# Two-layer graph network on one core: the first 24 groups' rows gathered ahead, eight of them straight from x

## The chip, the cores and the metric

One core of one Trainium2 chip. The metric is the device time of a whole execution in microseconds (us); three runs of the kernel before gave 2159.96, 2161.72 and 2162.61, median 2161.72. Names: PE is TensorE, DVE is VectorE, ACT is ScalarE, POOL is GpSimd, SP is SyncE (here it only issues DMAs).

## The reference, cut to what matters

Nodes: N = 3125 with 64 features. Edges: E = 103125, sorted by their `dst`. Layer 0 is an edge network followed by a node network; layer 1 is a softmax-weighted aggregation over eight heads.

```python
h = relu(layernorm(x))                                   # layer 0
e1 = relu(concat([edge_attr, h[src], h[dst]]) @ We1 + be1)
e_new = relu(e1 @ We2 + be2) @ We3 + be3
agg = segment_sum(e_new, dst)
x = x + mlp3(concat([h, agg]))                           # Wn1, Wn2, Wn3
h = relu(layernorm(x))                                   # layer 1
q = softmax(h[src] @ u - h[dst] @ u + c)                 # 8 heads
x = x + sum_m segment_sum(q[:, m] * h[dst] * w, src) @ var_w[m] + b
```

Since `h[src] @ We1[64:128]` is the same for every edge with one `src`, the kernel before computes it per node (table A) and gathers the product.

## The kernel before, in words

**Tiles and groups.** 128 edges make a tile, TG = 3 tiles a group (384 edges), RB = 4 groups a turn. There are 269 groups, numbered g = RB*t + j, and 807 tiles. Buffers with the index j (X, XT, H1, OT, BW, HK, slot_s) are four deep.

**Preparation.** SP loads x, then src, dst and edge_weight, then 19 weights. DVE normalises x (`layer_norm`, L985 to L1001); PE turns the indices (L1499) and the normalised nodes (L1491); ACT copies those into hT. PE multiplies hT with w_ab, ACT copies the result into table A and table B (`tab_a`, `tab_b`, L790). In the meantime DVE finds the first node of each group's window (base_g, L1043) and decides by `flag` (L1069) whether the fast bodies may run; each engine reads the flag before it branches. SP writes table A to HBM (L468). DVE splits table B into three bfloat16 parts (L1084 and L1087), and SP writes them (L525, `tB3`). ACT makes integer keys and writes them (L819 to L821, semaphore `next_out`), and the pairs of key and weight (L822 to L828, `keys_out`). POOL first writes constants: the loop at L667 fills twelve tiles, among them hT's last row, sT, nT2's last row, KBT and X.

**The loop over groups in layer 0** is the same list of steps on each engine, shifted against one another by `back`, and `over_groups` runs it: turns 0 and 1 and the turns with node work are written out, the others are a hardware loop. For a group g:

- SP: edge attributes into X (`edge_rows`, L486), the group's dst into KBT (L502), the following keys into HK (L510) and table B's window into BW (L515).
- POOL (`gathers0w`, L674): three indirect DMAs, each 128 rows of table A, into the right half of X[j]. It waits for `slots_ready`, which ACT raises when it has copied the group's indices into slot_s (L831). ACT does that for group g + 4 right after it has copied the transposed X of group g (L836).
- PE: `turn_w` transposes X (L1562) once rows and edges are in, `layer1_w` (L1571, L1572), `layer2_w` (L1580), `segment_w` (L1590) of one, two and three groups earlier, with a filler matmul ahead of each (L1554).
- ACT: the copies out of PSUM (L836, L842, L847). DVE: the windows OT and OE, the key comparisons (L1167) and the sum into sT (L1161).

Node work of finished chunks is put between the turns. After the last group come the last node chunks, the neighbour lists (L743) and then layer 1, whose gathers (L682) start when all its tables are written.

**The order of SP before the loop**: table A, four times edges and dst, the parts of table B, a wait for that write and for all three key writes, then HK(0), BW(0), HK(1), BW(1) and so on.

Of the kernel before, what the change touches and what calls it, by code (L numbers as in the profile page):

```python
# [8 lines left out]
ALU = mybir.AluOpType  # L9
ACT = mybir.ActivationFunctionType  # L10
AX_X = mybir.AxisListType.X
# [43 lines left out]
NOC = -(-NB // OB)  # L55
EPS = 1e-5
# [10 lines left out]
def chunk_cols(c):  # L67
    return c * CW, min(NPAD, c * CW + CW)

# [5 lines left out]
def build_gnn(nc, a, out):  # L75
# [15 lines left out]
    with ExitStack() as ctx:  # L91
# [3 lines left out]
        def sem(name):  # L95
# [10 lines left out]
        w_ex = sb("w_ex", [128, D])  # L106
        w2 = sb("w2", [DC, D])
# [52 lines left out]
        st = sb("st", [P, 4, NB])  # L160
        hT = sb("hT", [DC, NPAD])
# [14 lines left out]
            "p (k c e) -> p k c e", k=2, e=P)  # L176
        rows = smf[:].rearrange("p (b f) -> p b f", b=NB)
# [45 lines left out]
        key_w = Zf[0:IC, 0:2 * NIC * P].rearrange("p (c e t) -> p c e t", e=P, t=2)  # L223
        key_raw = found[0:IC].rearrange("p n t -> p (n t)")[:, 0:NIC * P].rearrange("p (c e) -> p c e", e=P)
# [9 lines left out]
        idx_in = sem("idx_in")  # L234
# [40 lines left out]
        u_out, v_out, hv_out = sem("u_out"), sem("v_out"), sem("hv_out")  # L275
        b_split, b_out, u_split = sem("b_split"), sem("b_out"), sem("u_split")
# [40 lines left out]
        LN = ("mean", "xc", "sq", "var", "rstd", "relu")  # L317
        dv.add(("mean", ""), ("xc", ""), "rawf", *((n, "") for n in LN[2:]))
        for k in (2, 3, 0, 1):
            dv.add(("turned", k), ("turned_f", k))  # L320
        dv.add("neg_u", "w_ex", ("turned", 4), ("turned", 5))
# [3 lines left out]
        ac.add(("std", ""), *(("hT", c) for c in range(NCH)), *TABLES, "w3T", "w3n")  # L325
# [22 lines left out]
        def over_groups(eng, body, depth=DEPTH, still=(), between=lambda s: None):  # L348
            t = 0
            while t < TURNS - 1:  # L350
                if t < 2 or t in still:
# [59 lines left out]
        def landed(eng, counter, t, j, each, last, per=RB):  # L411

            eng.wait_ge(counter, 16 * (each * t + (last if is_last(t, j, per) else each)))
# [13 lines left out]
        CONSTS = 22  # L427
        WIN_SPAN = []
        WL = 19
# [5 lines left out]
        def _(sp):  # L435
            sp.dma_start(x[:, 0:NB - 1, :], a["x"][0:N - NREM, :].rearrange(nodes, p=P)).then_inc(x_in, 16)
            of_edges = ((rawi[:, 0], a["src"]), (rawi[:, 1], a["dst"]), (raw[:, 2], a["edge_weight"]))
            for to, of in of_edges:
                by_tile = of[0:ELAST].rearrange("(q c p) -> q c p", c=NIC, p=P)
                sp.dma_start(to[0:ICF], by_tile[0:ICF]).then_inc(idx_in, 16)  # L440
                sp.dma_start(to[ICF:IC], by_tile[ICF:IC]).then_inc(idx_in, 16)
            sp.wait_ge(pads_zero, 1)
            sp.dma_start(x[0:NREM, NB - 1, :], a["x"][N - NREM:N, :]).then_inc(x_in, 16)
            sp.wait_ge(pads_zero, 4)
            for to, of in ((src_i, a["src"]), (dst_i, a["dst"]), (wgt, a["edge_weight"])):
# [6 lines left out]
                (w_ab[D:DC, 0:D], a["L0_gnn_be1"].unsqueeze(0)),  # L452
# [13 lines left out]

            done_act(sp, TABLES[-1])
# [25 lines left out]
            with sp.If(flag_):  # L493
# [11 lines left out]
                def tables0w(t, j):  # L505
# [5 lines left out]
                                 ).then_inc(hk_load[j], 16)  # L511
                    done(sp, f_h1, t, j, RB)
# [4 lines left out]
                def rows0w(t, j):  # L517
                    if not (isinstance(t, int) and t == 0):
                        edges0w(t, j)
                    tables0w(t, j)  # L520
# [14 lines left out]
                over_groups(sp, lambda t, j: back(rows0w, t, j, 0), still=STORE_TURNS, between=stores_between)  # L535
# [1264 lines left out]
```

## Time and profile before

| what | us |
|---|---|
| median of three runs | 2161.72 |
| the profiled execution's own time | 2169.66 |
| its span, first to last instruction | 2167.8 |
| busy PE / DVE / ACT / POOL in the span | 1556.9 / 1239.7 / 958.5 / 1580.1 |
| mean granted TensorE clock | 0.719 |

The profiled execution is 7.94 us above the median of the runs that were timed. All times inside it are counted from the span's start. The clock column is the share of full speed that TensorE was granted, 1.0 or 0.5. An idle time in square brackets stands before the instruction of its line, with what ended it.

### The profile page before, as it was taken

What the parts mean: (1) busy time and instruction counts of PE and PEld (TensorE: products, weight loads), DVE (VectorE), ACT (ScalarE), POOL (GpSimd) and SP (SyncE); (2) the same over time, 40 slices, a digit from 0 to 9 for tenths busy, and PEclk for the clock granted to TensorE, in tenths of its full rate; (3) what the DMA queues carried; (4) which work ended last, traced back from release to release, by engine and by line L of the source; (5) the groups of instructions that cost most, each with busy time, mean ns of one, the idle gap of its engine ahead of it and who ended that gap; (6) DMA issues with size and microseconds to landing.
All of it is one profiled execution on the core that took longest, in us unless ns stands there. A gap on an engine that the chain in (4) does not pass through costs nothing.

```text
span 2167.8 us, 51725 instructions
## 1 busy us (share of the span) xinstructions
PE 1556.9 (72%) x9785; PEld 1076.0 (50%) x9785; DVE 1239.7 (57%) x5302; ACT 958.5 (44%) x3017; POOL 1580.1 (73%) x1670
## 2 busy tenths in 40 slices
PE   3599898899899998899955555555555555555555
PEld 3355565565555555556534444444444444444444
DVE  7244343434444444434436777777777777777776
ACT  1233343333333333333415555555555555555553
POOL 4577777767777777777757777777777777777774
PEclk7799999979999999989965555555555555555555
DMA  3544445435545445545534344444434444344442
GB/s 92 97 102 101 97 101 101 102 76 110 102 96 106 98 102 101 102 85 106 109 76 107 101 102 102 101 103 101 103 101 102 102 102 101 102 103 101 103 101 70
DMA packets 374487, 215.12 MB, mean 99 GB/s; under 512 B 305723, under 2 KB 347645, under 8 KB 374412
## 3 DMA queue, kind: packets, MB, share of 16 engines
q0 software_dynamic: 65280, 110.69, 22.9%
q1 hardware_dynamic: 308708, 102.32, 20.8%
q10 hardware_dynamic: 424, 1.24, 0.3%
q8 instruction: 31, 0.51, 0.1%
q14 instruction: 44, 0.36, 0.1%
HBM read 207.24 MB, written 6.80 MB: 99 GB/s over the span
## 4 chain that ended last, share of the span: by engine, by line
POOL 47%; issue 28%; PE 17%; DMA 4%; DVE 2%; POOLq 1%; ACT 1%; SPq 0%; ACTq 0%; DVEq 0%
POOL G L682 32%; POOL X L674 15%; PE bank L1571 4%; PE bank L1554 3%; DMA X<-table_src,slot_s 3%; PE bank L1580 3%; PE bank L1562 2%; PE bank L1590 1%; PE bank L1572 1%; DMA keys<-no_key_i 1%; POOLq L358 0%; DMA BW<-table_dst_parts 0%; PE bank L1647 0%; PE bank L1615 0%; PE bank L1609 0%
## 5 line engine op out<-in xcount | busy, mean ns | idle before, releaser
L674 POOL DMA_INDIRECT X<-table_src,slot_s x806 | 773.8, 960 | 295.0 <-issue 257.9
L682 POOL DMA_INDIRECT G<-table_node_and_list,slot_s x806 | 762.4, 946 | 252.5 <-issue 241.3
L1734 PE MATMUL bank<-Q,G 128*64 128x128 f32 x1614 | 410.7, 427 | 390.2 <-DVE Q L1405 390.2
L1734 PEld LDWEIGHTS bank<-Q,G 128*64 128x64 f32 x1614 | 310.0, 223 | 407.6 <-DVE Q L1405 264.2
L919 ACT ACTIVATE EX<-L,most 128x8 f32<-128x8 f32 x807 | 183.6, 290 | 425.1 <-DVE most L1376 425.1
L1554 PE MATMUL bank<-filler 128*128 128x384 bf16 x1076 | 364.6, 339 | 2.8 <-issue 2.3
L1161 DVE TENSOR_TENSOR sT<-sT,bank 65x16 f32 x269 | 45.2, 168 | 561.5 <-PE bank L1590 510.4
L836 ACT COPY XT<-bank 128x384 f32<-128x384 f32 x269 | 128.9, 479 | 330.1 <-PE bank L1562 320.1
L1571 PE MATMUL bank<-XT,w_ex 128*64 128x384 f32 x538 | 245.8, 540 | 21.2 <-DMA BW<-table_dst_parts 21.2
L1580 PEld LDWEIGHTS bank<-w,H 65*128 65x128 f32 x1614 | 226.8, 200 | 0.0
L842 ACT ACTIVATE H<-bank 64x384 f32<-64x384 f32 x269 | 130.2, 484 | 207.6 <-PE bank L1572 204.6
L1580 PE MATMUL bank<-w,H 65*128 65x64 f32 x1614 | 216.8, 272 | 0.0
L1562 PE MATMUL bank<-ident,X 128*128 128x128 f32 x807 | 143.2, 288 | 84.0 <-DMA X<-table_src,slot_s 83.0
L1356 DVE TENSOR_TENSOR EQW<-G,key_back 128x192 f32<-128x192 f32 x269 | 96.3, 358 | 166.6 <-DMA G<-table_node_and_list,slot_s 166.4
L931 ACT ACTIVATE OT<-OD,one_col 48x384 bf16<-48x384 f32 x269 | 165.4, 615 | 23.8
L925 ACT ACTIVATE OD<-KBT,base_p 48x384 f32<-48x384 int32 x269 | 165.1, 614 | 10.7 <-DMA KBT<-in_dst 10.7
L1167 DVE TENSOR_SCALAR same<-HK,key_own 128x64 bf16<-128x64 int32 x807 | 154.5, 252 | 22.9 <-DMA HK<-keys 22.7
L1745 PE MATMUL bank<-R,w_z 65*64 65x64 f32 x1088 | 133.7, 317 | 45.3 <-ACT R L937 45.3
L1554 PEld LDWEIGHTS bank<-filler 128*128 128x128 bf16 x1076 | 130.2, 121 | 64.7 <-issue 64.0
L1405 DVE TENSOR_TENSOR Q<-OE,EX 128x384 f32<-128x384 f32 x269 | 150.0, 558 | 17.8
L1366 DVE TENSOR_REDUCE found<-EQW 128x384 f32 (+1 forms) x269 | 148.8, 553 | 13.9
L1562 PEld LDWEIGHTS bank<-ident,X 128*128 128x128 f32 x807 | 96.9, 145 | 119.9 <-issue 93.1
(195 smaller groups left out, 1961.4 us busy)
## 6 DMA issues: line engine op xcount, KB each, us to landing
KBT<-in_dst SPq DMA_DIRECT2D x536, 72.0 KB
HK<-keys SPq DMA_DIRECT2D x269, 96.0 KB
X<-in_edge_attr SPq DMA_DIRECT2D x268, 96.0 KB
X<-table_src,slot_s POOLq DMA_INDIRECT x806
G<-table_node_and_list,slot_s POOLq DMA_INDIRECT x806
BW<-table_dst_parts SPq DMA_DIRECT2D x269, 6.0 KB
UW<-table_logit_src_parts SPq DMA_DIRECT2D x269, 0.8 KB, 1.8
table_node_and_list<-sm SPq DMA_DIRECT2D x2, 640.0 KB
```

Of the source, the lines that this page charges most:

```text
L674: pool.indirect_dma_start(X[:, j, q, D:2 * D], None, tA, bass.IndirectOffsetOnAxis(ap=slot_s[:, j, q:q + 1], axis=0)).then_inc(gat_a[0][j] ...
L682: pool.indirect_dma_start(G[:, j, q, :], None, tH, bass.IndirectOffsetOnAxis(ap=slot_s[:, j, q:q + 1], axis=0)).then_inc(g_gather[j], 16)
L919: last = act.activation(EX[:, j, q], L[:, j, q], ACT.Exp, bias=most[:, j, q:q + 1], scale=1.0)
L925: act.activation(OD[:], KBT[:, j, :], ACT.Abs, bias=base_p[:, bass.ds(RB * t + j, 1)], scale=-1.0).then_inc(u_D, 1)
L931: act.activation(OT[:, j, :], OD[:], ACT.Relu, bias=one_col[:, 0:1], scale=-1.0).then_inc(u_OT, 1)
L1167: last = dve.tensor_scalar(same[:, j % 2, q, :], HK[:, j, q, :], key_own[:, bass.ds((RB * t + j) * TG + q, 1)], None, ALU.is_equal)
L1405: dve.tensor_tensor(Q[:, j % 2], OE[:, j].unsqueeze(2).to_broadcast([P, TG, M, WG]), EX[:, j].unsqueeze(3).to_broadcast([P, TG, M, WG]), A ...
L1554: pe.matmul(to[:, 0:384], filler[:, 0:128], filler[:], start=True, stop=True)
L1562: last = pe.transpose(bank[j % 2][:, q * P:(q + 1) * P], X[0:P, j, q, :], ident[0:P, 0:P])
L1571: pe.matmul(bank[2 + j % 2][0:D, 0:GE], w_ex[:], XT[:, j, :], start=True, stop=False)
L1580: last = pe.matmul(bank[4 + j % 2][0:P, q * D:(q + 1) * D], H1[:, j, q * P:(q + 1) * P], w2[:], start=True, stop=True)
L1734: last = pe.matmul(bank[2 + j % 2][0:D, 0:WM], G[0:P, j, q, 0:D], Q[:, j % 2, q].rearrange("p m n -> p (m n)"), start=(q == 0), stop=(q == ...
```

## The change

RAW = 2 turns (8 groups, 24 tiles) gather rows of x itself by `src_i`, with no table, as soon as src has been turned; src is loaded and turned ahead of everything else. DVE normalises the gathered rows in two batches of 12 tiles, and `bring` puts relu times the inverse deviation into X. These groups are multiplied by `w_raw` (We1's first 128 rows) in place of `w_ex`. Turns 2 to 5 (16 groups, 48 tiles) gather table A into a buffer of their own (EA, in `smf`) by `src_i`, without slot_s, and `bring` copies them into X. From turn 6 on all is as before; the first `slots_w` is for turn 6. The bias be1 moves from table A to table B. Turns 0 to 5 are written out on every engine but POOL. ACT, not POOL, writes hT's last row, nT2's last row and sT; the fills of KBT and X go. The table B split is done in halves, ACT copying and DVE subtracting. The keys are made after the layer norm; SP writes them ahead of table A, ACT the two short tails; HK(0) to HK(3) are loaded before the wait for table B's write.

```diff
+EARLY = 6
+RAW = 2
+NE = EARLY * RB * TG
+NRAW = RAW * RB * TG
+BATCH = NRAW // 2
+        EA = smf[:, 0:(NE + TG) * D].rearrange("p (e f) -> p e f", f=D)
+        AFTER_RAW = 3 * NIC * P // D
...
-                if t < 2 or t in still:
+                if t < ahead or t in still:
...
+            sp.wait_ge(keys_split, 1)
+            sp.dma_start(tK[0:ELAST]..., key_int).then_inc(next_out, 16)
             done_act(sp, TABLES[-1])
             sp.dma_start(tA.rearrange(nodes, p=P), tab_a).then_inc(tA_out, 16)
...
-                sp.wait_ge(b_split, PARTS)
+                sp.wait_ge(b_split, 2 * PARTS)
                 sp.dma_start(tB3..., b_parts...).then_inc(b_out, 16)
+                sp.wait_ge(next_out, 48)
+                for j in range(RB):
+                    keys0w(0, j)
                 sp.wait_ge(b_out, 16)
-                sp.wait_ge(next_out, 48)
...
+            def early_row(e):
+                return EA[:, (e + AFTER_RAW) % (NE + TG), :]
+            done_dve(pool, ("turned", 1))
+            for e in range(NRAW):
+                pool.indirect_dma_start(early_row(e), None, a["x"],
+                                        bass.IndirectOffsetOnAxis(ap=src_i[:, e:e + 1], axis=0)
+                                        ).then_inc(raw_gat[e // BATCH], 16)
+            def gathers_early(g):
+                for e in range(TG * g, TG * g + TG):
+                    pool.indirect_dma_start(early_row(e), None, tA, ...src_i[:, e:e + 1]...
+                                            ).then_inc(early_gat[g // RB - RAW], 16)
             def gathers0w(t, j):
-                done(pool, slots_ready[0], t, j)
+                pool.wait_ge(slots_ready[0], RB * (t - EARLY) + j + 1)
...
-                over_groups(pool, lambda t, j: back(gathers0w, t, j, 0))
+                for g in range(RAW * RB, EARLY * RB):
+                    if TG * g + AFTER_RAW == NE + TG:
+                        pool.wait_ge(keys_split, 2)
+                        done_pe(pool, ("turn", 5))
+                    gathers_early(g)
+                over_groups(pool, gathers0w_in, begin=EARLY, ahead=0)
...
             with act.If(flag_):
+                for k in range(PARTS):
+                    for half in range(2):
+                        b = half_blocks(half)
+                        if k > 0:
+                            act.wait_ge(b_rest, 2 * k - 2 + half + 1)
+                        act.copy(b_parts[:, b, k, :], tab_b[:, b, :]).then_inc(b_split, 1)
                 edge_keys()
-                over_groups(act, body0w, STAGES, NODE_TURNS, nodes_between)
+                raw_std(1)
+                over_groups(act, body0w, STAGES, NODE_TURNS, nodes_between, ahead=EARLY)
...
+            def raw_sums(k):
+                t, e, xs = f"raw{k}", slice(k * BATCH, (k + 1) * BATCH), raw_rows(k)
+                dve.wait_ge(raw_gat[k], 16 * BATCH)
+                (reduce, subtract the mean, square, reduce: four operations of 128x768)
+            raw_sums(0)
             flag_ = load_flag(dve)
             with dve.If(flag_):
-                (three copies and two subtractions of 128x1600)
+                for k in range(PARTS - 1):
+                    for half in range(2):
+                        b = half_blocks(half)
+                        dve.wait_ge(b_split, 2 * k + half + 1)
+                        dve.tensor_tensor(tab_b[:, b, :], ..., ALU.subtract).then_inc(b_rest, 1)
+            raw_inverse(0)
+            raw_sums(1)
+            raw_inverse(1)
...
+            def bring(t, j):
+                g = RB * t + j
+                if g >= EARLY * RB:
+                    return
+                e0 = (TG * g + AFTER_RAW) % (NE + TG)
+                done(dve, f_T, t, j, RB)
+                if g < RAW * RB:
+                    done_dve(dve, ("rstd", f"raw{TG * g // BATCH}"))
+                    dve.scalar_tensor_tensor(out=X[0:P, j, :, D:2 * D], in0=EA[:, e0:e0 + TG, :], scalar=0.0,
+                                             in1=st_raw[:, 3, ...], op0=ALU.max, op1=ALU.mult).then_inc(f_bring, 1)
+                else:
+                    dve.wait_ge(early_gat[g // RB - RAW], 16 * RB * TG)
+                    dve.tensor_copy(X[0:P, j, :, D:2 * D], EA[:, e0:e0 + TG, :]).then_inc(f_bring, 1)
...
             def body0w(t, j):
+                if isinstance(t, int):
+                    back(bring, t, j, -1)
...
-                landed(pe, gat_a[0][j], t, j, TG, QREM)
+                if isinstance(t, int) and t < EARLY:
+                    done(pe, f_bring, t, j)
+                else:
+                    landed(pe, gat_a[0][j], t - EARLY, j, TG, QREM, at=t)
...
-                pe.matmul(bank[2 + j % 2][0:D, 0:GE], w_ex[:], XT[:, j, :], start=True, stop=False)
+                first = w_raw if isinstance(t, int) and t < RAW else w_ex
+                pe.matmul(bank[2 + j % 2][0:D, 0:GE], first[:], XT[:, j, :], start=True, stop=False)
```

## Rows read from the trace of the kernel before

**Rows 1.** Page, costliest groups: count, busy us, mean ns, then idle before and its releaser.
```profile
L674 POOL DMA_INDIRECT X<-table_src,slot_s x806 | 773.8, 960 | 295.0 <-issue 257.9
```

**Rows 2.** Timeline of GpSimd in three stretches: start us, duration us, operation, idle before it.
```profile
8.25 2.77 POOL L667 MEMSET sT<- 65x3200 f32 x1
...
17.91 1.39 POOL L667 MEMSET X<- 128x1536 f32 x1
46.15 2.20 POOL L674 DMA_INDIRECT X<-table_src,slot_s  x1 [26.85 <-issue]
...
83.79 0.94 POOL L674 DMA_INDIRECT X<-table_src,slot_s  x1 [13.37 <-ACT slot_s L831]
...
151.82 0.94 POOL L674 DMA_INDIRECT X<-table_src,slot_s  x1 [0.30 <-issue]
...
1087.10 0.94 POOL L674 DMA_INDIRECT X<-table_src,slot_s  x1 [0.30 <-issue]
```

**Rows 3.** Waits of GpSimd from 100 to 1090 us (waited for: us in total, times, longest).
```profile
POOL X L674 <- ACT slot_s L831: 23.1, 44, 4.3
```

**Rows 4.** Timeline of TensorE in the preparation, at the first bodies and in a low-clock stretch.
```profile
16.47 4.26 PE L1499 MATMUL bank<-ident,sm 115*128 115x115 f32 x21 [16.47 <-DVE sm L1018]
...
79.35 1.51 PE L1571 MATMUL bank<-XT,w_ex 128*64 128x384 f32 x2 [21.16 <-DMA BW<-table_dst_parts]
...
81.55 0.84 PE L1562 MATMUL bank<-ident,X 128*128 128x128 f32 x3
...
87.80 0.49 PE L1562 MATMUL bank<-ident,X 128*128 128x128 f32 x3
...
453.96 0.85 PE L1562 MATMUL bank<-ident,X 128*128 128x128 f32 x3
...
459.68 0.85 PE L1562 MATMUL bank<-ident,X 128*128 128x128 f32 x3
```

**Rows 5.** Waits of the SyncE queue from 0 to 120 us.
```profile
SPq L508 <- DMA keys<-no_key_i: 19.0, 1, 19.0
```

**Rows 6.** Timeline of the SyncE queue (DMA issues) from 0 to 86 us.
```profile
39.16 0.39 SPq L468 DMA_DIRECT2D table_src<-ab  x1
...
49.26 0.39 SPq L525 DMA_DIRECT2D table_dst_parts<-G  x1
...
69.93 0.35 SPq L515 DMA_DIRECT2D BW<-table_dst_parts  x1
```

**Rows 7.** DMA from 0 to 12 us: GB/s in 40 slices of 0.3 us.
```profile
GB/s 0 0 0 0 0 0 68 176 210 238 277 288 290 275 225 218 242 260 252 236 239 227 275 275 239 239 299 251 287 239 251 278 197 166 109 47 62 14 10 23
```

**Rows 8.** Timeline of VectorE from 0 to 86 us.
```profile
11.64 1.82 DVE L987 TENSOR_REDUCE st<-x 128x25 f32<-128x1600 f32 x1 [8.89 <-DMA x<-in_x]
...
15.24 1.08 DVE L1018 CAST sm<-ab 115x1792 f32<-115x1792 int32 x1
...
20.77 1.82 DVE L999 SCALAR_TENSOR_TENSOR h<-h,st 128x1600 f32<-128x1600 f32 x1
22.51 0.98 DVE L1033 CAST dst_i<-bank 128x460 int32<-128x460 f32 x1
...
37.36 1.07 DVE L1072 SCALAR_TENSOR_TENSOR found<-sm 115x896 f32<-115x896 f32 x1
...
47.41 1.82 DVE L1084 CAST G<-ab 128x1600 bf16<-128x1600 f32 x1
...
55.03 1.16 DVE L1147 TENSOR_SCALAR OT<-KBT,base_p 48x384 bf16<-48x384 int32 x3 [1.74 <-issue]
```

**Rows 9.** Timeline of ScalarE from 0 to 86 us.
```profile
54.07 0.94 ACT L817 CAST h<-found 115x896 int32<-115x896 f32 x1 [1.45 <-issue]
```

**Rows 10.** DMA from 0 to 100 us: issues, KB each, median us to landing.
```profile
table_dst_parts<-G SPq DMA_DIRECT2D x1, 1200.0 KB, 6.3
```

**Rows 11.** Windows: length, busy us (x) by engine; granted TensorE clock, DMA share, GB/s.
```profile
66.00:68.00 2.00, 0.00 (x0) 0.00 (x0) 0.00 (x0) 0.00 (x0) 1.61 (x2) 0.50 0.43 41
...
80.00:100.00 20.00, 20.00 (x129) 12.06 (x128) 6.72 (x34) 8.78 (x25) 12.46 (x13) 0.93 0.46 94
```

More of the change, by code:

```diff
@@ L68, in chunk_cols, with half_blocks @@
     return c * CW, min(NPAD, c * CW + CW)
+def half_blocks(half):
+    return slice(half * (NB // 2), NB if half else NB // 2)
 def out_blocks(c):
@@ L233, in build_gnn @@
         weights_in = sem("weights_in")
-        idx_in = sem("idx_in")
+        src_in, idx_in = sem("src_in"), sem("idx_in")
+        rows_const = sem("rows_const")
+        raw_gat = [sem(f"raw_gather{k}") for k in range(2)]
+        early_gat = [sem(f"early_gather{k}") for k in range(EARLY - RAW)]
+        f_bring = sem("f_bring")
         x_in = sem("x_in")
@@ L324, in build_gnn @@
         TABLES = [("ab", c) for c in range(NCH)]
-        ac.add(("std", ""), *(("hT", c) for c in range(NCH)), *TABLES, "w3T", "w3n")
+        ac.add(("std", ""), *(("hT", c) for c in range(NCH)), *TABLES, "w3T", "w3n", ("std", "raw0"), ("std", "raw1"))
         for c in range(NCH):
@@ L409, in is_last, with landed @@
             return isinstance(t, int) and per * t + j == NG - 1
-        def landed(eng, counter, t, j, each, last, per=RB):
-            eng.wait_ge(counter, 16 * (each * t + (last if is_last(t, j, per) else each)))
+        def landed(eng, counter, t, j, each, last, per=RB, at=None):
+            eng.wait_ge(counter, 16 * (each * t + (last if is_last(t if at is None else at, j, per) else each)))
         def load_flag(eng):
@@ L533, in stores_between @@
                             node_rows(c)
-                over_groups(sp, lambda t, j: back(rows0w, t, j, 0), still=STORE_TURNS, between=stores_between)
+                over_groups(sp, lambda t, j: back(rows0w, t, j, 0), still=STORE_TURNS, between=stores_between, ahead=EARLY)
             with sp.Else():
@@ L774, in slots @@
                 act.copy(slot_d[:, j, :], dst_i[:, bass.ds(g * TG, TG)]).then_inc((slots_ready[0], slots_g)[l], 1)
+            act.wait_ge(win_dve, 4)
+            for to in (hT[D:DC, :], nT2[D:DC, :]):
+                act.activation(to, ones[D:DC, 0:1].to_broadcast([1, NPAD]), ACT.Copy).then_inc(rows_const, 1)
+            act.activation(sT[:], ones[0:DC, 0:1].to_broadcast([DC, NPAD]), ACT.Copy, scale=0.0).then_inc(rows_const, 1)
             norm_std("", 0, NB)
@@ L780, in _ @@
                 act.copy(hT[0:D, lo:hi], bank[c % 2][0:D, 0:hi - lo]).then_inc(act_step, 1)
-            done_dve(act, ("turned_f", 1))
-            act.wait_ge(const_ready, CONSTS)
-            for j in range(RB):
-                act.copy(slot_s[0:P, j, :], src_i[:, j * TG:(j + 1) * TG]).then_inc(slots_ready[0], 1)
             for c in range(NCH):
                 b = chunk_blocks(c)
+                if c == 2:
+                    act.wait_ge(keys_ready, 1)
+                    act.copy(key_int, key_raw).then_inc(keys_split, 1)
                 done_pe(act, ("ab", c))
@@ L1033, in turned @@
                 step(dve.tensor_copy(by_turn((src_i, dst_i, wgt)[what]), of))
-                if what < 2:
-                    step(dve.tensor_copy(by_turn((src_f, dst_f)[what]), of))
-            for k in (2, 3, 0, 1):
-                turned(k)
+                if what == 1:
+                    step(dve.tensor_copy(by_turn(dst_f), of))
+            dve.wait_ge(src_in, 2 * 16)
+            step(dve.tensor_copy(raw[:, 0], rawi[:, 0]))
+            for k in (0, 1):
+                turned(k)
+            dve.wait_ge(x_in, 32)
+            layer_norm("", 0, NB, h[:], raw_floats)
+            dve.scalar_tensor_tensor(out=key_raw, in0=raw[:, 1], scalar=KEY, in1=raw[:, 0], op0=ALU.mult,
+                                     op1=ALU.add).then_inc(keys_ready, 1)
+            for k in (2, 3):
+                turned(k)
+            done_dve(dve, ("turned", 1))
+            dve.tensor_copy(src_f[:, 0:NT - 1], src_i[:, 0:NT - 1])
             dve.tensor_copy(src_f[0:EREM, NT - 1:NT], src_i[0:EREM, NT - 1:NT])
@@ L1069, in _ @@
             dve.tensor_copy(flag_i[:, 0:1], flag[:, 1:2]).then_inc(flag_ready, 1)
-            dve.scalar_tensor_tensor(out=key_raw, in0=raw[:, 1], scalar=KEY, in1=raw[:, 0], op0=ALU.mult,
-                                     op1=ALU.add).then_inc(keys_ready, 1)
             last_tile = slice(NT - 1, NT)
@@ L1287, in _ @@
             with dve.If(flag_):
-                over_groups(dve, body0w, STAGES, NODE_TURNS, nodes_between)
+                bring(0, 0)
+                over_groups(dve, body0w, STAGES, NODE_TURNS, nodes_between, ahead=EARLY)
                 dve.wait_ge(f_acc, NG)
@@ L1682, in _ @@
             with pe.If(flag_):
[L1683 removed]
+                over_groups(pe, body0w, STAGES, NODE_TURNS, nodes_between, ahead=EARLY)
             with pe.Else():
```

123 lines of the change are left out of this document (78 added, 45 removed).

## The prediction

> **What bounds the kernel now.** I read the page's costliest groups first, then GpSimd's timeline, then its waits, then who ended the long idle times of the preparation. The page shows 806 gathers of 960 ns with idle time of `issue` before them [rows 1]; the timeline shows what that means: in the steady part the gathers stand 1.25 us apart (0.94 busy, 0.30 idle), three to a group, so a group costs GpSimd 3.75 us. Gather 72 (counted from 0, the first of group 24) starts at 151.82, the last of the 806 at 1087.10 [rows 2]: 733 steps in 935.3 us, 1.276 each. It waits for slot_s 44 times, 23.1 us in all and 4.3 at the longest [rows 3]; 0.30 of each is the idle that every gather has, so about 10 us are real. TensorE at full clock is the faster of the two: its transposes of groups 2 and 4 are at 81.55 and 87.80, 3.1 us a group [rows 4]. So GpSimd's pace carries layer 0, and a gather that starts earlier there moves everything behind it.
>
> Two things hold the start back. Table A is issued at 39.16 [rows 6] and the first gather starts at 46.15; after 18 gathers GpSimd is idle 13.37 us until 83.79 [rows 2], because slot_s of group 6 follows the transpose of group 2, and TensorE stood 21.16 us before layer1(0) at 79.35 for BW(0) [rows 4]. BW(0) is issued at 69.93 [rows 6], behind 19.0 us of SyncE waiting for the key writes [rows 5]. The number that decides is T, the start of layer1(0): 79.35 now.
>
> **What the first gather after the change can do.** Group 24 is the first with slot_s; its slot follows the transpose of group 20. From T to the transpose of group 2 are 2.20 us, from that transpose to the released gather of group 6 2.24 (81.55 to 83.79), and 18 groups lie between 2 and 20: gather 72 starts at T + 2.2 + 2.24 + 18 x 3.1 = T + 60.2 [rows 2, 4]. With T unchanged that is 139.6 in place of 151.82: 12.2 us are won by the buffer alone, since TensorE does the early groups at 3.1 us and not at GpSimd's 3.75. The rest is what T wins.
>
> **The change part by part, towards T.**
>
> Loads. Data flows at about 250 GB/s from 1.8 us on [rows 7]. src (402 KB) takes 1.6 us, x behind it (781 KB) 3.1 us: src in at about 4, x at 8; x now is there at 11.64 [rows 8], its last piece queued behind all indices. The cast of src is half of 1.08, its seven transposes a third of 4.26 [rows 4, 8], the two copies out 0.98 and about 0.8 [rows 8]: DVE ends with them at 8, just as x arrives. The layer norm starts 3.6 earlier and is 0.5 shorter (src's cast is out of it): 4.1 us. key_raw (1.07) now stands behind it, but the four copies dropped or moved pay for that, and node transposes cover both.
>
> Constants. GpSimd's fills of 2.77 (three) and of 1.39 (two, one of them 17.91's) leave it, 11 us [rows 2]; ScalarE takes three of them while it waits for the layer norm, so they cost nothing. GpSimd is free at about 8 and starts the raw gathers at 8.5: 24 x 1.25 = 30, done at 38.5, landed at 41.
>
> To the flag. The chain from layer norm to flag is unchanged, ahead of key_raw's present start (37.36 [rows 8]): 33.3 in place of 37.4. Then three tiny key operations (0.4) and four new ones of 768 columns. A full row of 1600 took 1.82 and 896 took 1.07 [rows 8], so 0.93 each, 3.7 together: 37.4. Its input landed at 26. ScalarE: square root 0.35, two key issues 0.7, flag 1.5: 40.0.
>
> Split of table B. Now five passes of 1.82 on DVE [rows 8], issued at 49.26 [rows 6]. After: six half copies on ScalarE (115x896 took 0.94 [rows 9], so 0.87 for 800) and four half subtractions of 0.93 on DVE, interleaved: about 6.0. Issue at 46.0, 3.2 earlier. The write takes 6.3 [rows 10]; the 805 KB of key pairs now leave ScalarE at 49, and at 250 GB/s two such transfers in one another's way add 1 to 3: landed at 53.5. HK loads are issued in the meantime. BW(0) is issued at 54 and lands 2 to 9.4 us later (9.4 is 69.93 to 79.35): 56 to 63.4.
>
> DVE's own chain. Inverse, second batch (3.7) to 48.7; square root and inverse to 49.5; weights and two copies 2.1; key_own and key_back 2.0; entry into the bodies 1.7 (the idle of 55.03 [rows 8]); `bring` between 0.22 (192 of 1600 columns at 1.82) and 0.6, I take 0.3; then the transpose 0.87 and a copy 0.5: 57.5.
>
> The larger of the two ends decides; I take T = 60, bounds 57.5 and 64.
>
> Beside the path. The early table gathers start at about 41.5 (46.15, less the 4.4 by which table A's write comes sooner) and need 48 x 1.25 = 60 us: landed at 104. `bring` of group 20, which waits for all twelve gathers of its turn, stands at T + 2.2 + 17 x 3.1 = 115: 11 us to spare. GpSimd then idles until 120, so 24 more groups of buffer are not 24 groups won. The wait for keys_split in front of group 11 ends at 47.6, its gather is due at 53. `bring` is one step ahead of the transpose, and DVE is busy 6.72 of 20 us at 3.1 us a group [rows 11], so it is hidden; without that cover it would cost 24 x 0.3 = 7.
>
> **Sum.** Gather 72 at 60 + 60.2 = 120.2, not 151.82: 31.6 us earlier. What follows runs at GpSimd's pace as before, and layer 1 starts from layer 0's end. The profiled execution would take 2169.66 - 31.6 = 2138.1; against the median that is 2161.72 - 31.6 = 2130.
>
> **Two places where a slower start may hide.** The stretch from 66 to 68 moved 41 GB/s at a DMA share of 0.43 with nothing but gathers and key pairs under way [rows 11]. It follows the key tail, 85 pieces of 4 bytes (L820); after the change such a stretch would come at about 41, and again with the 8-byte pieces behind the key pairs at 57 to 61, where it can hold BW. It is inside the bounds of T.
>
> The gather at 46.15 took 2.20 and not 0.94; DVE passes lay beside it (one of 1.82 at 47.41) [rows 2, 8]. The Trainium skill (SBUF — State Buffer, section SBUF: two separate sides) says that GpSimd cannot write descriptors while a two-port DVE operation, such as an fp32 copy within SBUF, holds the port they share. By that rule the raw gathers, laid beside the layer norm, would be slowed.
>
> **Rivals.**
> 1. DVE slows the raw gathers. For it: that one row of 2.20; against it: nearly all gathers beside DVE work are 0.94. If half of 24 pay 1.26, the second batch lands at 56 and T = 56 + 3.7 + 8.8 = 68.5: 23 us, 2139. If all pay, T is 83.6 and 8 us are left, 2154.
> 2. The bodies start no earlier, as the DMA queues hold BW until 79: 12.2 us, 2149.5.
> 3. The lead is partly given back. TensorE's clock falls elsewhere once all is shifted, and the real waits of 10 us [rows 3] double: 2140.
> 4. The same in the other direction, the 10 us of real waits do not come: 2120.
> 5. Slower than before: the clock stays at half through the early bodies. It is 0.50 before 80 us, and the mean of 0.93 from 80 to 100 [rows 11] shows it rising only when the bodies run. At half clock a group takes 5.72 (453.96 to 459.68 [rows 4]), 2.6 more; 22 groups cost 57.6, gather 72 is at 178, and the time is 2188. It decides from 12 groups on. Against it: the fillers stay, and the rise came within a few groups of 79.35.
>
> **How the numbers follow.** Forecast 0.60 (its own range 2125 to 2137), rival 1 0.11, rival 2 0.08, rival 3 0.09, rival 4 0.08, rival 5 0.04. The range 2119 to 2150 leaves out rival 5 and the far end of rival 1. About 0.2% (4.3 us) is what a measurement can tell from no change. Slower by more than that is rival 5 and a little unknown, 0.05; within it 0.02; faster 0.93.
>
> **What would show it.** Gathers of x from about 8.5 us on, 1.25 apart; the layer norm's first reduce near 8; table B's write issued near 46; layer1(0) near 60; GpSimd idle some 18 us before the first gather with slot_s at about 120; TensorE's transposes 3.1 us apart from group 2 to 20. Wrong if T stays above 70, if the early groups take over 3.5 us each, or if the last gather is not near 1055.

## The result, and the profile after

The changed kernel takes 2140.36 us (median of seven runs, 2138.55 to 2152.39) beside 2161.72 for the kernel before in the same seven rounds: ratio 0.9911, interval 0.9896 to 0.9926. It is faster by 21.4 us. The forecast was 2130, a gain of 31.6; the time lies inside the range 2119 to 2150 and outside the forecast's own 2125 to 2137. The two profiled executions took 2169.66 and 2146.33, 23.3 apart. A second set of four runs of the same changed kernel, on another chip, had a median of 2136.6 (2135.68 to 2140.36), 26.5 below the kernel before there (2163.13); so the gain can be told to 21 to 27 us and no closer.

GpSimd's timeline after, in three stretches (start us, duration us, operation, idle time before it and what ended it):

```profile
8.94 1.10 POOL L704 DMA_INDIRECT sm<-in_x,src_i  x1 [1.55 <-DVE src_i L1103]
10.34 0.95 POOL L704 DMA_INDIRECT sm<-in_x,src_i  x1 [0.30 <-issue]
...
51.17 0.95 POOL L710 DMA_INDIRECT sm<-table_src,src_i  x1 [8.09 <-issue]
...
127.91 1.08 POOL L718 DMA_INDIRECT X<-table_src,slot_s  x1 [14.98 <-ACT slot_s L894]
...
1063.86 0.95 POOL L718 DMA_INDIRECT X<-table_src,slot_s  x1 [0.30 <-issue]
...
1111.30 0.95 POOL L729 DMA_INDIRECT G<-table_node_and_list,slot_s  x1 [7.21 <-DMA table_node_and_list<-sm]
```

The first gather of x stands at 8.94 (forecast 8.5). The first gather of table A comes 8.09 after the last raw one. Gather 72 is at 127.91, where it was at 151.82 [rows 2]: 23.9 earlier. The last gather of layer 0 is at 1063.86, from 1087.10 [rows 2]: 23.2 earlier. That is the 23.3 by which the two profiled executions differ: between these two nothing was lost or won behind gather 72. That they agree so closely is partly luck. In the profile of the repeated run (below) gather 72 is at 128.58 and the last gather at 1056.99, 30.1 earlier than before; the part behind gather 72 scatters by 7 us and more, with no edit to explain it. What the change does is to be read from the first 128 us.

TensorE's timeline after, same columns:

```profile
61.30 0.87 PE L1687 MATMUL bank<-ident,X 128*128 128x128 f32 x3 [20.97 <-DVE X L1243]
...
67.29 1.51 PE L1697 MATMUL bank<-XT,w_raw 128*64 128x384 f32 x2 [3.85 <-issue]
```

67.29 is T, the start of layer1(0), 79.35 before [rows 4] and 60 in the forecast. Gather 72 stands 60.6 behind it (forecast 60.2). So the gain at gather 72 is 12.1 from T and 12.2 from the buffer (79.35 + 60.2 = 139.6 in place of 151.82), less 0.4. What is missing is in T: 7.3 us.

The SyncE queue after (issues, x4 is four together):

```profile
36.82 0.39 SPq L494 DMA_DIRECT2D table_src<-ab  x1
...
47.82 0.39 SPq L555 DMA_DIRECT2D table_dst_parts<-G  x1
48.77 8.66 SPq L536 DMA_DIRECT2D HK<-keys  x4
59.18 5.18 SPq L544 DMA_DIRECT2D BW<-table_dst_parts  x4
```

VectorE after, same columns, and its waits from 38 to 68 us (waited for: us in total, times, longest):

```profile
5.21 0.67 DVE L1108 CAST sm<-ab 115x896 f32<-115x896 int32 x1 [2.44 <-DMA ab<-in_src]
...
9.69 1.82 DVE L1059 TENSOR_REDUCE st<-x 128x25 f32<-128x1600 f32 x1 [1.04 <-DMA x<-in_x]
11.54 1.82 DVE L1061 SCALAR_TENSOR_TENSOR h<-st,x 128x1600 f32<-128x1600 f32 x1
...
23.98 0.57 DVE L1118 CAST src_f<-src_i 128x805 f32<-128x805 int32 x1
...
43.01 3.87 DVE L1186 TENSOR_TENSOR ab<-ab,G 128x768 f32<-128x768 f32 x4 [3.77 <-ACT G L956]
...
50.30 0.95 DVE L1165 TENSOR_REDUCE st_raw<-sm 128x12 f32<-128x768 f32 x1 [3.28 <-DMA sm<-in_x,src_i]
...
60.80 0.63 DVE L1243 SCALAR_TENSOR_TENSOR X<-sm,st_raw 128x192 f32<-128x192 f32 x2 [2.04 <-issue]
...
DVE st_raw L1165 <- DMA sm<-in_x,src_i: 3.3, 1, 3.3
```

The DMA view of the same profile from 30 to 80 us has the time from issue to landing (KB, us) of the two tables' writes:

```profile
table_dst_parts<-G SPq DMA_DIRECT2D x1, 1200.0 KB, 9.1
table_src<-ab SPq DMA_DIRECT2D x1, 800.0 KB, 12.1
```

Here the 7.3 us can be followed. Table B's write is issued at 47.82, not 46.0 (1.8 late), and lands 9.1 later at 56.9, where the forecast gave it 7.5 (1.6). The four HK loads hold SyncE's queue from 48.77 to 57.43, where four issues of 0.4 would take 1.6 (one at 65.48 takes 0.38); of this only the 0.5 behind the landing counts. From there SyncE needs 1.75 to the issue of BW(0) at 59.18, most of it to read where the window begins (kernel L543), where the forecast had 0.5 (1.3). So BW(0) is issued 5.2 late; layer1(0) starts 8.1 later, where the forecast had 6 (2.1). Beside this path VectorE waits 3.28 for the second batch of raw rows and starts it at 50.30; the forecast had it landed at 41. DMA windows after (stretch, length, busy us (x) of the engines, granted clock, DMA share, GB/s) show two stretches in which much is busy and little moves:

```profile
42.00:48.00 6.00, 0.00 (x0) 0.00 (x0) 3.98 (x5) 5.25 (x7) 0.95 (x1) 0.50 0.89 116
61.00:66.00 5.00, 2.15 (x8) 1.43 (x8) 3.70 (x15) 0.96 (x2) 3.78 (x5) 0.50 0.59 64
```

The DMA engines are busy (shares of 0.89 and 0.59) and move 116 and 64 GB/s. Before, the stretch from 66 to 68 was of that kind [rows 11]. Both come after a small write of ScalarE: the key tail of 85 pieces of 4 bytes (issued at 39.28), and the pairs' tail of 85 pieces of 8 bytes (50.13). Whether they come from it is what the experiments ask.

### The profile page after: what moved, and what is told of

Read it like the earlier page. It is cut to its first block, busy times and chain, and to the rows that moved or that the text cites. A ratio compares the mean times of both kernels' runs of the same rounds, so it can differ in the third digit from the quotient of the medians.

```text
span 2144.6 us, 51346 instructions
## 1 busy us (share of the span) xinstructions
PE 1575.0 (73%) x9785; PEld 1092.5 (51%) x9785; DVE 1247.5 (58%) x5335; ACT 971.2 (45%) x3005; POOL 1576.4 (74%) x1665
## 4 chain that ended last, share of the span: by engine, by line
POOL 41%; PE 27%; issue 23%; DMA 6%; DVE 1%; ACT 1%; POOLq 1%; SPq 0%; ACTq 0%; DVEq 0%
POOL G L729 32%; POOL X L718 9%; PE bank L1697 6%; PE bank L1676 6%; PE bank L1706 5%; DMA X<-table_src,slot_s 4%; PE bank L1687 3%; PE bank L1716 2%; PE bank L1698 2%; DMA HK<-keys 1%; DMA keys<-no_key_i 0%; PE bank L1735 0%; POOLq L379 0%; PE bank L1773 0%; DMA x<-in_x 0%
## 5 line engine op out<-in xcount | busy, mean ns | idle before, releaser
L718 POOL DMA_INDIRECT X<-table_src,slot_s x734 | 704.4, 960 | 247.5 <-issue 204.9
L1676 PE MATMUL bank<-filler 128*128 128x384 bf16 x1076 | 372.5, 346 | 2.6 <-ACT st_raw L859 2.4
L1706 PEld LDWEIGHTS bank<-w,H 65*128 65x128 f32 x1614 | 233.6, 205 | 0.0
L1706 PE MATMUL bank<-w,H 65*128 65x64 f32 x1614 | 223.0, 277 | 0.0
L1687 PEld LDWEIGHTS bank<-ident,X 128*128 128x128 f32 x807 | 103.7, 148 | 98.2 <-issue 76.8
```

The lines of the kernel that those rows point to most:

```text
L718: pool.indirect_dma_start(X[:, j, q, D:2 * D], None, tA, bass.IndirectOffsetOnAxis(ap=slot_s[:, j, q:q + 1], axis=0)).then_inc(gat_a[0][j] ...
L1676: pe.matmul(to[:, 0:384], filler[:, 0:128], filler[:], start=True, stop=True)
L1687: last = pe.transpose(bank[j % 2][:, q * P:(q + 1) * P], X[0:P, j, q, :], ident[0:P, 0:P])
L1706: last = pe.matmul(bank[4 + j % 2][0:P, q * D:(q + 1) * D], H1[:, j, q * P:(q + 1) * P], w2[:], start=True, stop=True)
```

## The experiments

Theory A: the two small-piece writes slow other DMAs, and so hold the second raw batch, the HK queue and table B's write. Theory B: the order of SyncE does it, four HK loads queued ahead of BW. (In each expectation A and B are the two outcomes that this run was to decide between, which are not always these two.) Of each kernel T, gather 72 and the last gather of layer 0 are compared, beside the time. The kernel before, run with each of the three series, took 2162.09, 2163.12 and 2163.13.

### The small pieces as one row

```diff
-act.dma_start(tK[ELAST:E].rearrange("(p c) -> p c", c=1), key_rem_i[0:EREM])
+act.dma_start(tK[ELAST:E].unsqueeze(0), row_ki[:])         # 340 B, made in one partition
...
-act.dma_start(tE[2*ELAST:2*E].rearrange("(p t) -> p t", t=2), key_rem[0:EREM])
+act.dma_start(tE[2*ELAST:2*E].unsqueeze(0), row_kw[:]...)  # 680 B
```

Both writes (rows_both), and the 4-byte one alone (rows_key_only):

> The changed kernel with both key tails (85 keys, and 85 pairs of key and weight) made a second time in one partition and written as one row of 340 and one of 680 bytes, in place of 85 pieces of 4 and 85 pieces of 8 bytes. Theory A (the small pieces hold up every other DMA): the write of table A (issued 36.8) is seen by GpSimd at 44 and not at 51.2, the wait for the last key write (8.8 us) falls to about 3, the second batch of raw rows is in before DVE asks for it (idle 3.3 us goes), BW(0) lands within 3 us of its issue; layer1(0) at 61 (59 to 63) and not 67.3, gather 72 at about 121.6, time 6 us below the changed kernel: 2134. Theory B (the queues are simply full of SyncE's edge, dst and table loads): the same number of bytes and nearly the same pieces, so layer1(0) stays within 1.5 us of 67.3 and the time within 2 us of 2140.

> As the run before it, but only the tail of the keys (4-byte pieces) is a row; the 85 pairs stay pieces of 8 bytes. Theory A: the slow stretch from 42 to 48 us goes, the one from 62 to 66 stays and holds BW(0): table A seen at 44, layer1(0) at 65, time 2138. Theory B: as the changed kernel, 2140.

Measured: 2136.03 (0.9878, 0.9861 to 0.9894) and 2136.57 (0.989, 0.9872 to 0.9908). T is 64.78 and 65.19, gather 72 at 125.26 and 124.86. VectorE's wait ahead of the second batch is gone (it starts at 47.08 and 46.34), and table B's write lands sooner. Its line in rows_key_only:

```profile
table_dst_parts<-G SPq DMA_DIRECT2D x1, 1200.0 KB, 6.5
```

It is 6.5 in rows_both too. The seven profiles of the changed kernel and its variants that write the 4-byte pieces have 9.1, 9.3 and five times 16.9 to 17.9; the five that write a row in their place have 6.4 or 6.5. So the 4-byte tail holds the raw rows and table B's write; the 8-byte tail shows nothing more. It can hold table A's write as well: that took 12.1 to 12.6 in three of the seven and 5.7 to 5.9 in the other four, 5.5 or 5.6 with a row. (The first table gather is at 44.08 and 42.96, not 51.17, but also at 43.65 in the repeated run with the pieces, so this alone shows nothing.) The four HK issues still take 8.7.

For T, which theory A had at 61 in rows_both, this edit alone is not enough. It fell by 2.1 to 2.5, and it was 64.92 to 68.13 in the five profiles with raw rows and neither this edit nor the next one. The times, too, are no better than the 2136.6 of the changed kernel's second set.

The same edit in the kernel before:

> The kernel before with the same two rows in place of the small pieces. Theory A: SyncE's wait for the last key write, which ended at 68.7, ends at about 61, and BW(0) needs 3 us and not 9.3: layer1(0) at 66 to 68 and not 79.35, the whole of it passed on to the end: 2149 to 2151. Theory B: within 2 us of 2161.7.

Measured: 2153.46 (0.9963, 0.9946 to 0.9979). SyncE's wait for the key writes is 11.3 in place of 19.0 [rows 5], layer1(0) at 69.74 in place of 79.35, gather 72 at 142.11. Theory A had 66 to 68 for layer1(0): BW(0) needed 5.5 from its issue at 64.23, not 3. Table B's write, which goes out ahead of the pieces here, lands as fast as before (6.4 and 6.3); what the pieces delayed is the keys' own landing. So they had a cost before the change too, about 8 us of the time. One of its six executions took 4131.81. It is in the median of 2153.46 and not in the ratio; the other five took 2148.36 to 2155.98, median 2151.29. No trace of it was kept, so what it ran and why stays open. The later kernels write tail and end marks as one row.

### HK behind BW

```diff
-                sp.wait_ge(next_out, 48)
-                for j in range(RB):
-                    keys0w(0, j)
                 sp.wait_ge(b_out, 16)
+                for j in range(RB):
+                    windows0w(0, j)
+                sp.wait_ge(next_out, 48)
+                for j in range(RB):
+                    keys0w(0, j)
```

Alone (bw_first), and with both tails as rows, each written together with its end marks (rows_bw_first):

> The changed kernel with SyncE's order at the start turned: after table B's write has landed BW(0) to BW(3) are issued first, then HK(0) to HK(3), which the change put ahead of that wait. Theory A (the four HK issues hold the queue for 8.7 us, since table B's 3200 pieces fill it, and BW(0), issued at 59.2 and not at 54, waits behind them): BW(0) issued at 54 to 55, layer1(0) at 61 to 63.5 and not 67.3, all of it passed on: 2135. Theory B (BW(0) is late because of the 8-byte pieces from 61 to 66 alone): layer1(0) no more than 1.5 us earlier, time within 2 of 2140.

> Both: BW ahead of HK, and the key tails as rows, each now in one piece with the end marks behind it (two DMAs fewer). Theory A: the two causes add up, layer1(0) is held by DVE's own chain only: 60 (59 to 61.5), which is the value of the forecast; gather 72 at 120.5, time 2131 to 2133. Theory B (one of them alone does it): no earlier than the better of the two alone, 64.8.

Measured: 2141.13 (0.9898, 0.9878 to 0.9919) and 2132.21 (0.9853, 0.9836 to 0.9869). The waits of the SyncE queue of bw_first from 0 to 120 us, and of its issues the last of table B and the first of BW:

```profile
SPq L542 <- DMA table_dst_parts<-G: 16.5, 1, 16.5
...
47.58 0.39 SPq L555 DMA_DIRECT2D table_dst_parts<-G  x1
65.28 4.29 SPq L544 DMA_DIRECT2D BW<-table_dst_parts  x4
```

And of rows_bw_first, with the start of layer1(0):

```profile
SPq L549 <- DMA table_dst_parts<-G: 6.0, 1, 6.0
...
46.95 0.39 SPq L562 DMA_DIRECT2D table_dst_parts<-G  x1
55.10 5.64 SPq L551 DMA_DIRECT2D BW<-table_dst_parts  x4
60.86 2.00 SPq L543 DMA_DIRECT2D HK<-keys  x4
...
60.66 1.51 PE L1709 MATMUL bank<-XT,w_raw 128*64 128x384 f32 x2 [1.13 <-issue]
```

Table B's write from issue to landing, in bw_first and in rows_bw_first:

```profile
table_dst_parts<-G SPq DMA_DIRECT2D x1, 1200.0 KB, 16.9
...
table_dst_parts<-G SPq DMA_DIRECT2D x1, 1200.0 KB, 6.4
```

These two times are the key to the case. With nothing queued between, the write issued at 47.58 lands 16.9 later, BW(0) goes out at 65.28, and so putting BW first wins nothing (T 67.01; theory A had 61 to 63.5). With the tails as rows as well, it lands after 6.4 and BW(0) goes out at 55.10, 1.7 behind the landing; layer1(0) is at 60.66, and the four HK issues behind BW take 2.00 and not 8.66. Two gates stood in the way: the landing of table B's write, and the queue that four HK loads hold. In rows_both the write landed at 54.4, and the queue was free at 57.2, 2.8 later; in bw_first the queue was free, and the write landed at 64.5. Only both edits bring T to 60.7, gather 72 to 120.69 and the forecast's numbers; the two kernels of the last section have them as well, with T at 61.65 and 61.81. That rows_bw_first also has two DMAs fewer than rows_both is not tried by itself, but little is left for it: of the 4.1 us between their T, 1.0 is the earlier issue of table B's write and 2.8 the queue. In the time rows_bw_first is 8.9 us below bw_first of the same series, and their intervals are apart. The expectation that VectorE's chain alone would hold layer1(0) then is not borne out: group 0 was turned and copied by 58.8 (the copy is ScalarE's), and TensorE still stood idle 1.13. It waits there for nothing but this copy, OT and BW(0), and OT was made by 57.9; so BW(0), 5.6 after its issue, is still the last.

### Twice as many small pieces

```diff
+act.dma_start(tJ[0:EREM].rearrange("(p c) -> p c", c=1), key_rem_i[0:EREM])      # spare memory
+act.dma_start(tJ2[0:2*EREM].rearrange("(p t) -> p t", t=2), key_rem[0:EREM])
```

Both are waited for with the others (next_out and keys_out 64 in place of 48). Beside it, on the same chip, the changed kernel again:

> The changed kernel with each of the two writes in small pieces (85 of 4 bytes, 85 of 8 bytes) made once more, to spare memory, and waited for like the others: 170 pieces, 1 KB more. Theory A (small pieces hold up the other DMAs): the last key write lands 5 us or more later than 48.8, layer1(0) at 71 or later, time 4 us or more above the changed kernel. Theory B: 1 KB is nothing, within 1.5 us of it.

> The changed kernel once more, unedited, beside these three. If the profiles of the first job and of the changed kernel are typical, layer1(0) is at 65 to 68; the first gather of table A, at 51.2 in its first profile and at 43.3 to 44.0 in three kernels with the same pieces, falls on either side. Time 2138 to 2142.

Measured: 2140.49 (0.9904, 0.9879 to 0.9929) and 2136.6 (0.9883, 0.9858 to 0.9908). T is 67.53 and 67.82, gather 72 at 128.29 and 128.58, VectorE's wait 3.75 and 4.50, table B's write landed after 17.3 and 17.6. Theory A had a T of 71 or more. In this form it falls: the delay doesn't grow with the number of pieces. The repeated run came out 1.4 below its expected 2138. The Trainium skill (DMA: Bandwidth & Descriptors, section Specifications) says that transfers below 512 B are done as read-modify-write; if each of the 85 pieces cost such a step and this were the delay, twice the pieces would cost twice, and this run does not show that. That the 4-byte pieces are in it stands (VectorE waited 1.86 to 4.50 for the second batch in all six profiles with raw rows that write them, and not at all in the five that write a row; the landings of table B's write part in the same way). How such a write delays others by 3 to 11 us, and why by so different amounts in runs of one kernel, stays open. So does whether it is the size of the pieces or their spread over 85 partitions, which the row changes together.

### What the raw rows and the buffer are worth

RAW = 0: all 24 early groups gather table A, and the two batches of VectorE go (no_raw). Then the early turns as 4 and as 10 in place of 6:

```diff
-EARLY = 6
+EARLY = 10
...
+                    if TG * g >= RING:                 # the buffer holds 25 groups: used as a ring
+                        pool.wait_ge(f_bring, g - RING // TG + 1)
```

> The changed kernel without rows straight from x: all 24 early groups gather table A, no batches on DVE. Theory A (GpSimd's stream counts): 72 gathers at 1.25 us from 51.2 on end at 141.2 and not at 112.9; the first bring waits for 12 of them, layer1(0) at about 70; gather 72 at 141, 13 us later than now: 2153. Rival (the two batches on DVE, 7.6 us, take back what the early rows give): layer1(0) earlier than 67.3 and time within 3 us of 2140.

> The changed kernel with 16 groups in the buffer. Theory A: gather 48 at layer1(0) + 4.6 + 10 x 3.09 = 102.9, gather 72 30 us later at 133 and not 127.9; time 5 us above the changed kernel: 2145. Rival (the size of the buffer does not matter): within 2 us of 2140.

> The changed kernel with 40 groups, not 24, gathered into the buffer, which is used as a ring of 25 groups. GpSimd stood idle 15.0 us before gather 72, waiting for slot_s. Theory A (each further group in the buffer turns 3.75 us of GpSimd's pace into 3.1 of TensorE's, until GpSimd has no idle time left): gather 120 at layer1(0) + 4.6 + 34 x 3.09 = 177 and not 188, time 11 us below the changed kernel: 2129. Rival (TensorE is the bound anyway and its stretches of low clock eat the lead): within 3 us of 2140.

Measured: no_raw 2155.98 (0.9974, 0.9958 to 0.999), early4 2142.58 (0.9915, 0.9884 to 0.9946), early10 2128.64 (0.9836, 0.9818 to 0.9854). GpSimd's first table gather and first gather by slot_s in no_raw:

```profile
50.30 1.10 POOL L710 DMA_INDIRECT sm<-table_src,src_i  x1 [42.91 <-issue]
...
144.87 0.94 POOL L718 DMA_INDIRECT X<-table_src,slot_s  x1 [4.01 <-ACT slot_s L894]
```

T is 69.13, hardly worse, but 72 gathers now stand behind table A: 50.30 + 72 x 1.25 = 140.3, and gather 72 comes at 144.87 with 4.01 idle before it. The raw rows are worth 17 us at this point and 15 to 19 of the time, because GpSimd, idle otherwise until table A is written, does a third of the early gathers in that time; the expectation had 13. Its rival, that VectorE's two batches take the gain back, fell, as T is no earlier without them. Table A's write took 12.2 to land here, as in the changed kernel's first profile (12.1); where it lands after 5.7, the early stream starts 7 earlier, and the raw rows are worth less at this point: an estimate is 10, the 17 less those 7. Without them the change was worth 6.

The same lines of early4 and early10 (the first gather by slot_s, which is gather 48 and gather 120):

```profile
101.05 1.07 POOL L719 DMA_INDIRECT X<-table_src,slot_s  x1 [25.75 <-ACT slot_s L899]
```

```profile
177.68 1.07 POOL L719 DMA_INDIRECT X<-table_src,slot_s  x1 [9.98 <-ACT slot_s L899]
```

GpSimd is idle 25.75, 22.32 (repeated run; 14.98 in the first, whose table A was late) and 9.98 us before it. That idle time is lead not used: more early groups turn it into gathers. From 6 to 10 turns gather 120 moves from 188.64 and 188.82 to 177.68 (expected: 188 to 177), and the last gather from 1056.99 (the repeated run) to 1046.02. From 4 to 6 turns gather 72 moves from 131.52 to 127.91 and 128.58, but the times don't part: early4's ratio is that of the changed kernel's first set (0.9911), and its interval overlaps that of the second (0.9858 to 0.9908).

### Everything together

Rows, BW first, and 10 or 12 early turns:

> BW ahead of HK, the key tails as rows, and 40 groups in the buffer. Theory A: layer1(0) at 60.7, gather 120 at 60.7 + 4.6 + 34 x 3.09 = 170.4 (GpSimd's own stream from 44.2 would reach it at 164.2), 18 us earlier than in the changed kernel: 2122. Rival (the two gains overlap, or low clock eats the lead): not below the 2128.6 of the 40 groups alone by more than 2.

> The same with 48 groups in the buffer. Theory A: GpSimd's stream reaches gather 144 at 194.2, its slot_s would be ready at 60.7 + 4.6 + 42 x 3.09 = 195.1, so its idle time is gone; the wait of bring for all twelve gathers of turn 11 (landed at 197, wanted at 193) costs about 3. 1 to 3 us better than 40 groups: 2119 to 2121. Rival (no idle time was left to win): equal to 40 groups within 1.5.

Measured: 2120.03 (2118.38 to 2124.01; 0.9801, 0.9778 to 0.9824) and 2125.1 (2118.78 to 2127.95; 0.9831, 0.9806 to 0.9856). GpSimd in best10:

```profile
43.93 1.70 POOL L720 DMA_INDIRECT sm<-table_src,src_i  x1 [2.48 <-issue]
...
172.85 1.09 POOL L728 DMA_INDIRECT X<-table_src,slot_s  x1 [4.48 <-ACT slot_s L906]
...
1042.96 0.94 POOL L728 DMA_INDIRECT X<-table_src,slot_s  x1 [0.30 <-issue]
...
1090.61 0.95 POOL L739 DMA_INDIRECT G<-table_node_and_list,slot_s  x1 [7.20 <-DMA table_node_and_list<-sm]
```

T is 61.65 and the idle time before the first gather by slot_s is down to 4.48. best10 beats both kernels, by 43 and by 17 to 20 us. With 12 turns the last gather comes at 1040.01, another 2.9 earlier, but the median is not lower, and above the expected 2119 to 2121; the spreads overlap, and which of the two is better is open.

## Why the prediction was right, and where not

The measured time lies inside the range and not in the forecast's own 2125 to 2137. Part of that is luck: 2139 and 2140 are also the numbers of rivals 1 and 3, whose mechanisms were not what made it. The buffer's half of the gain came as worked out; the other half, T, did not.

**What bounds layer 0: right.** GpSimd's pace passes a change at gather 72 on to the last gather, 928 to 936 later in the table, whatever its start. The last column is the time that table B's write took from issue to landing.

| kernel | T | gather 72 | gather 72 less T | last gather | median | table B's write |
|---|---|---|---|---|---|---|
| before | 79.35 | 151.82 | 72.5 | 1087.10 | 2161.7 | 6.3 |
| after | 67.29 | 127.91 | 60.6 | 1063.86 | 2140.4 | 9.1 |
| after, again | 67.82 | 128.58 | 60.8 | 1056.99 | 2136.6 | 17.6 |
| pieces_double | 67.53 | 128.29 | 60.8 | 1057.25 | 2140.5 | 17.3 |
| bw_first | 67.01 | 127.55 | 60.5 | 1059.96 | 2141.1 | 16.9 |
| rows_key_only | 65.19 | 124.86 | 59.7 | 1052.78 | 2136.6 | 6.5 |
| rows_both | 64.78 | 125.26 | 60.5 | 1054.73 | 2136.0 | 6.5 |
| rows_bw_first | 60.66 | 120.69 | 60.0 | 1049.60 | 2132.2 | 6.4 |
| no_raw | 69.13 | 144.87 | 75.7 | 1073.01 | 2156.0 | 17.5 |

**T + 60.2: right** within 0.6 in each kernel with six early turns and raw rows. TensorE's early groups are 3.09 apart (forecast 3.1), and `bring` (0.34 to 0.36 for each, forecast 0.3) costs nothing on the path.

**T = 60: wrong, outside its bounds of 57.5 to 64.** It is 67.29. By the steps of the prediction:

- Loads: the layer norm starts at 9.69 for 8, as x landed 1.7 later. Table B's write goes out 1.8 late, at 47.82 for 46.0.
- "Landed at 53.5", table B's write, 7.5 us after its issue: this is the term that was mis-sized, by 1.6 in the changed kernel's first profile and by 10.1 in its second (17.6). With the 4-byte tail as a row it lands 6.4 or 6.5 after its issue, at 53.3 to 54.4, which is the forecast's value.
- "HK loads are issued in the meantime", priced at nothing: 8.66 us of queue, 11.40 in the repeated run, behind which BW stands. On the path this cost 0.5 in the first profile and nothing in the second, as the write landed at 56.9 and 64.9. It costs 2.8 as soon as the write is fast (rows_both), and with BW first the four take 2.00.
- "BW(0) is issued at 54", 0.5 behind the landing: 1.7 to 1.8, as SyncE first reads where the window begins.
- "Lands 2 to 9.4 us later", taken as 6: 8.1 in the first profile and 2.1 in the second. The sooner BW(0) went out, the longer it took: in the kernels with raw rows 1.7 to 2.2 where it was issued behind 65, 5.6 to 8.1 where it was issued at 55 to 59. So T came out alike in both profiles.
- The second raw batch "landed at 41": it came at 50.3. The gathers ended at 43.1 for 38.5, 4.6 late, and their landing took 7.2 and not 2.5. The first batch was in before VectorE asked for it (35.33); when it landed is not seen.
- VectorE's own chain: its steps in the prediction add up to 57.0, with `bring` at 55.3. `bring` came at 60.80, since the second batch began 5.3 late, and the first turned group was copied by 62.7. BW(0) was the later one, by 4.6.

The prediction named the slow stretches, put them at 41 and at 57 to 61, and then let them be "inside the bounds of T". The first came at 42 to 48. The bounds were too narrow: a row with 41 GB/s at a share of 0.43 [rows 11], and 19.0 us of waiting for the key writes [rows 5], were what a wider bound had to be made from. The sign "the last gather near 1055" is met in the repeated run (1056.99) and missed by 8 in the first profile (1063.86).

**GpSimd idle 18 before gather 72:** 14.98, and 22.32 in the repeated run. The early table gathers began at 51.17, not 41.5, so they used up more of the time, and at 43.65 in the repeated run; T came later by 7.3 and gave some back.

**Rival 1** (VectorE slows the raw gathers) came to 4 us in size and to nothing on the path. The 24 gathers took 34.1 and not 30. GpSimd in the stretch beside the layer norm:

```profile
11.60 2.59 POOL L704 DMA_INDIRECT sm<-in_x,src_i  x1 [0.31 <-issue]
14.49 2.09 POOL L704 DMA_INDIRECT sm<-in_x,src_i  x1 [0.30 <-issue]
16.89 0.95 POOL L704 DMA_INDIRECT sm<-in_x,src_i  x1 [0.30 <-issue]
...
19.39 1.60 POOL L704 DMA_INDIRECT sm<-in_x,src_i  x1 [0.30 <-issue]
...
23.80 0.95 POOL L704 DMA_INDIRECT sm<-in_x,src_i  x1 [0.30 <-issue]
...
28.80 1.67 POOL L704 DMA_INDIRECT sm<-in_x,src_i  x1 [0.30 <-issue]
```

VectorE beside them, with the operation at 11.54 shown above:

```profile
13.94 1.82 DVE L1065 TENSOR_TENSOR ab<-h 128x1600 f32<-128x1600 f32 x1
...
18.35 1.82 DVE L1071 SCALAR_TENSOR_TENSOR h<-h,st 128x1600 f32<-128x1600 f32 x1
...
28.65 1.00 DVE L1130 TENSOR_TENSOR rel_g<-dst_f,base_g 128x807 f32<-128x807 f32 x1
```

Four of them took 2.59, 2.09, 1.60 and 1.67. Each began while VectorE ran an operation with two SBUF inputs (11.54, 13.94, 18.35, 28.65), and each ended 0.82 or 0.83 behind the end of that operation. The one at 23.80 took 0.95 beside the fast cast at 23.98 (805 columns in 0.57), but it had begun before the cast. The Trainium skill (SBUF — State Buffer, section SBUF: two separate sides) says that the port pair which both engines share is taken for a whole instruction, by a VectorE operation in a two-port mode, such as a fast copy within SBUF, or by one with two SBUF inputs against a GpSimd operation that reads SBUF. The gathers read their indices there. By that rule the trace agrees for the second kind; the first kind, which the prediction named, is not shown here, as no gather began within a fast cast or copy.

**Rivals 2 and 5** did not come: T moved by 12, and the clock of the early bodies rose to full about 5 us after T. **Rival 3**, lead given back by low clock: not by 10 us. Summed over 20 us windows from 100 to 1080, the granted clock was at half for 164 us after and for 99 before, and yet the last gather kept 23.2 of 23.9. The waits for slot_s from 129 to 1070 us are 27.6 in 62 times, some 9 of it real as before [rows 3]; so **rival 4** did not come either.

Two profiled executions of the changed kernel have T and gather 72 within 0.7 of each other and the last gather 6.9 apart (935.9 and 928.4 behind gather 72). That is scatter between runs, and it goes through all kernels: before and after 935 to 936, bw_first 932.4, rows_both 929.5, rows_bw_first 928.9. The sum of half clock doesn't sort them (99, 164, 120, 143 and 145 us, and 100 in the repeated run). What makes these 7 us is open. A difference of a few us in the last gather of two single profiles therefore shows nothing; T and gather 72 are what the experiments are read from.

## What to carry to other kernels

When an engine's pace carries a long loop, price the start of the loop from the queue that feeds it: when the write that the first body needs lands, and what stands in the queue between that landing and the load. Look at both, as an edit at one gate wins little while the other holds: here neither edit alone moved T clear of its scatter, and both together did. A stretch in which the DMA engines are busy and move little is a term of the sum and not a bound; look for what was issued just ahead of it. Idle time of the carrying engine just before its first dependent instruction is lead that a deeper buffer can use: here 4 more turns of it gave 8 to 12 us.

## What was not expected of the hardware

- Behind a write of 85 pieces of 4 bytes a write of 1.2 MB took 9.1 to 17.9 us to land (seven profiles), and 6.4 or 6.5 with one row of 340 bytes, or of 1.2 KB with the end marks, in place of the pieces (five). From 42 to 48 us the DMA engines were 0.72 to 0.91 busy at 83 to 116 GB/s with the pieces, and 0.39 to 0.57 at 101 to 138 with the row. Twice the pieces cost no more. The two stretches in rows_bw_first:

```profile
42.00:48.00 6.00, 0.00 (x0) 0.00 (x0) 5.77 (x8) 5.40 (x8) 4.82 (x4) 0.50 0.47 110
61.00:66.00 5.00, 5.00 (x17) 1.97 (x16) 2.33 (x12) 1.45 (x3) 3.78 (x4) 0.64 0.72 146
```

  The 146 GB/s of the second are no effect of the rows: the bodies run by then. In rows_both, where they hardly do yet, it is 86 GB/s, and 28 to 84 with pieces. So the second slow stretch isn't shown to come from the 8-byte pieces.
- Four DMA issues of 0.4 each took 8.7 to 12.1 us on the SyncE queue when issued within 2.8 us behind the write of table B's parts, and 2.0 to 2.2 behind the small loads of BW, when that write had landed.
- An indirect gather of 128 rows takes 0.94 to 0.95, and up to 2.6 when it begins while VectorE runs an operation with two SBUF inputs; the four shown above end 0.82 or 0.83 behind that operation.
